# A feed-forward down projection computed in three passes of high and low parts, spread over the hidden pieces

**Trace summary.** How to read it: one execution, slowest core, us unless ns; L and a number is a source line. 1 busy time by engine, 2 the same in 40 slices (tenths; PEclk the granted TensorE clock), 3 DMA queues, 4 the chain that set the end, 5 groups by cost and what they waited for, 6 DMA issues and landing times. The chain is left out here.

```text
span 966.1 us, 16464 instructions
## 1 busy us (share of the span) xinstructions
PE 874.3 (90%) x5355; PEld 732.7 (76%) x5358; DVE 702.7 (73%) x1170; ACT 566.5 (59%) x1367; POOL 510.9 (53%) x401
## 2 busy tenths in 40 slices
PE   3899999999996788999999999999999856997997
PEld 2788898898886566788888888888888643775674
DVE  5878787877868887888888888888888545667411
ACT  3776757666753555677777776777776433553310
POOL 2667657756655003566676666666666427453000
PEclk9999999999997899999999999999999877998899
DMA  9110011011000001010101010000100002000001
GB/s 302 56 45 34 10 43 43 0 43 43 12 1 1 0 2 55 1 56 1 54 0 54 0 54 0 36 18 6 48 1 12 1 4 92 1 1 1 0 1 44
DMA packets 9205, 28.45 MB, mean 29 GB/s; under 512 B 1584, under 2 KB 6256, under 8 KB 6864
## 3 DMA queue, kind: packets, MB, share of 16 engines
q1 hardware_dynamic: 9168, 27.98, 8.3%
HBM read 26.93 MB, written 1.05 MB: 29 GB/s over the span
## 5 line engine op out<-in xcount | busy, mean ns | idle before, releaser
L155 PE MATMUL bank<-xT_hi,a_w_hi 128*128 128x512 f32 x256 | 111.8, 437 | 3.4 <-DVE xT_lo L146 3.4
L155 PE MATMUL bank<-xT_hi,a_w_lo 128*128 128x512 f32 x256 | 102.3, 400 | 0.0
L155 PE MATMUL bank<-xT_lo,a_w_hi 128*128 128x512 f32 x256 | 102.1, 399 | 0.0
L1144 POOL TENSOR_TENSOR a_swapped<-a_swapped,rope 128x512 f32<-128x512 f32 x64 | 88.6, 1405 | 9.2 <-ACT a_swapped L1217 9.2
L155 PE MATMUL bank<-a_w_hi,xT_hi 128*128 128x256 f32 (+1 forms) x256 | 92.0, 360 | 1.3 <-DVE a_qT L1338 1.0
L404 POOL TENSOR_TENSOR a_swapped<-a_swapped,rope 128x512 f32<-128x512 f32 x32 | 49.1, 1535 | 75.7 <-ACT a_swapped L507 75.7
L155 PE MATMUL bank<-a_w_lo,xT_hi 128*128 128x256 f32 (+1 forms) x256 | 86.4, 338 | 0.0
L155 PE MATMUL bank<-a_w_hi,xT_lo 128*128 128x256 f32 (+1 forms) x256 | 86.4, 337 | 0.0
L1125 POOL TENSOR_TENSOR a_w_lo<-a_w_raw,a_w_hi 128x512 fp32r<-128x512 f32 (+1 forms) x30 | 48.1, 1603 | 30.7 <-ACT a_w_hi L1210 30.7
L116 POOL TENSOR_TENSOR ln_rstd<-ln_var_eps,ln_power 128x4 f32<-128x4 f32 x12 | 13.2, 1106 | 90.4 <-DVE ln_var_eps L110 80.9
L155 PEld LDWEIGHTS bank<-xT_hi,a_w_hi 128*128 128x128 f32 x256 | 48.9, 191 | 14.9 <-DVE a_qT L1338 4.7
(11 more groups left out here) (227 smaller groups left out, 2798.0 us busy)
## 6 DMA issues: line engine op xcount, KB each, us to landing
a_w_raw<-in_w SPq DMA_DIRECT2D x8, 1280.0 KB, 5.5
a_w_raw<-in_w SPq DMA_DIRECT2D x8, 1024.0 KB, 4.8
x_ffn_w<-in_ffn_w SPq DMA_DIRECT2D x2, 1024.0 KB, 10.9
x<-in_x SPq DMA_DIRECT2D x1, 1024.0 KB, 5.8
ctx<-in_ctx SPq DMA_DIRECT2D x1, 1024.0 KB, 18.0
out<-x SPq DMA_DIRECT2D x1, 1024.0 KB, 4.5
f_gate_int<-in_ffn_gate SPq DMA_DIRECT2D x1, 704.0 KB, 4.3
f_up_int<-in_ffn_up SPq DMA_DIRECT2D x1, 704.0 KB, 5.6
```

Of the source, the lines that this page charges most:

```text
L155: last = pe.matmul(out, w, x, start=(kts[0] == 0 and i == 0), stop=(kts[-1] == KT - 1 and i == len(passes) - 1))
L1144: pool.tensor_tensor(sw, sw, rope1[:, 1:2, :].to_broadcast([128, HB, S]), ALU.mult).then_inc(sine_done, 1)
```

**Timings so far.**

- time, median of 3 runs: 967.37 us (967.13 to 969.77)
- the profiled execution, its own time: 967.84 us
- span of that execution's trace: 966.1 us
- TensorE busy: 874.3 us (90%)
- VectorE, ScalarE, GpSimd busy: 702.7, 566.5, 510.9 us
- TensorE busy, 900 to 950 us of the span: 48.3 of 50 us
- VectorE, ScalarE, GpSimd busy in the same stretch: 11.5, 9.3, 0.0 us
- granted TensorE clock, 890 to 900, 900 to 910, 910 to 950 us: 0.50, 0.89, 1.00

**Computes.**

```python
def _layernorm(x, axis=-1, eps=1e-05):
    m = jnp.mean(x, axis=axis, keepdims=True)
    v = jnp.var(x, axis=axis, keepdims=True)
    return (x - m) / jnp.sqrt(v + eps)

def _L1_ffn_ref(x, wq_gate, s_gate, wq_up, s_up, wq_down, s_down):
    def _qlinear(x, wq, scale):
        W = (wq.astype(jnp.float32) - 128.0) * scale[:, None]
        return jnp.einsum('bsd,hd->bsh', x, W)
    gate = jax.nn.silu(_qlinear(x, wq_gate, s_gate))
    up = _qlinear(x, wq_up, s_up)
    return _qlinear(gate * up, wq_down, s_down)
...
x = x + _L1_ffn_ref(_layernorm(x, axis=-1), L1_ffn_wq_gate, L1_ffn_s_gate,
                    L1_ffn_wq_up, L1_ffn_s_up, L1_ffn_wq_down, L1_ffn_s_down)
```

**Change tried.** The down projection of `swiglu` gets operands split into a high and a low part in F32R, as the gate and up products have them. ScalarE copies each hidden piece into its high part and VectorE subtracts to get the low part; GpSimd does the same for the down weights at the start of `swiglu`. TensorE runs three matmuls (high x high, high x low, low x high) in place of one float32 matmul. It does so one hidden piece at a time, two units behind the gate and up products, into four sums that stay open (two token groups of 128 in each of two banks) until the sixth piece.

```diff
--- before.py
+++ after.py
@@ -1930,12 +1930,21 @@
             w_hi, w_lo, s_in = ({n: kept[k.format(n)] for n in names} for k in ("{}_hi", "{}_lo", "s_{}"))
             d_w = kept["d_w"]
             gate = [sb(f"gate_act{i}", [128, HN]) for i in range(2)]
-            hidden = sb("hidden", [128, len(HC), HN])
+            hidden = [sb(f"hidden{i}", [128, HN]) for i in range(2)]
+            hidden_hi = sb("hidden_hi", [128, len(HC), HN], F32R)
+            hidden_lo = sb("hidden_lo", [128, len(HC), HN], F32R)
+            d_hi = sb("down_w_hi", [128, len(HC), D], F32R)
+            d_lo = sb("down_w_lo", [128, len(HC), D], F32R)
             PROJ, YY = banks[0:4], banks[4:8]
 
             projected = sem("f1_projected")
             silu_done = sem("f1_silu")
             gated = sem("f1_gated")
+            hidden_high = sem("f1_hidden_hi")
+            hidden_low = sem("f1_hidden_lo")
+            down_high = sem("f1_down_hi")
+            down_low = sem("f1_down_lo")
+            downed = sem("f1_downed")
             summed = sem("f1_summed")
             added = sem("f1_added")
             units = [(c, m) for c in range(2) for m in range(len(HC))]
@@ -1944,10 +1953,24 @@
                 @block.gpsimd
                 def _(pool):
                     norm.pool(pool, 5, 1)
+                    last = len(HC) - 1
+                    pool.wait_ge(ffn1_down_ready, 2)
+                    pool.tensor_copy(d_hi[:, 0:last, :], d_w[:, 0:last, :]).then_inc(down_high, 1)
+                    pool.tensor_copy(d_hi[0:HC[-1], last, :], d_w[0:HC[-1], last, :]).then_inc(down_high, 1)
+                    pool.wait_ge(down_high, 2)
+                    pool.tensor_tensor(d_lo[:, 0:last, :], d_w[:, 0:last, :], d_hi[:, 0:last, :].bitcast(F32), ALU.subtract).then_inc(down_low, 1)
+                    pool.tensor_tensor(d_lo[0:HC[-1], last, :], d_w[0:HC[-1], last, :], d_hi[0:HC[-1], last, :].bitcast(F32), ALU.subtract).then_inc(down_low, 1)
 
                 @block.scalar
                 def _(act):
                     norm.scalar(act, 3, 0)
+                    def hidden_copy(u):
+
+                        r, m = HC[units[u][1]], units[u][1]
+                        act.wait_ge(gated, u + 1)
+                        if u >= len(HC):
+                            act.wait_ge(downed, u - len(HC) + 1)
+                        act.activation(hidden_hi[0:r, m, :], hidden[u % 2][0:r, :], ACT.Copy).then_inc(hidden_high, 1)
                     for u, (c, m) in enumerate(units):
                         r = HC[m]
                         if u == 2:
@@ -1957,29 +1980,44 @@
                             act.wait_ge(gated, u - 1)
                         act.activation(gate[u % 2][0:r, :], PROJ[2 * (u % 2)][0:r, :], ACT.Silu,
                                        scale=s_in["gate"][0:r, m:m + 1]).then_inc(silu_done, 1)
+                        if u:
+                            hidden_copy(u - 1)
+                    hidden_copy(len(units) - 1)
 
                 @block.vector
                 def _(dve):
                     def residual(j):
-                        dve.wait_ge(summed, j + 1)
+                        if j % 2:
+                            dve.wait_ge(downed, (j // 2 + 1) * len(HC))
+                        else:
+                            dve.wait_ge(summed, j // 2 + 1)
                         xs = x[:, 2 * j:2 * j + 2, :]
                         dve.tensor_tensor(xs, xs, YY[j][:, :].rearrange("p (b n) -> p b n", b=2), ALU.add).then_inc(added, 1)
                     norm.vector_stats(dve, 5, 1)
                     norm.vector_low(dve, 2, 0)
                     norm.vector_apply(dve, 5, 1)
+                    def hidden_rest(u):
+
+                        r, m = HC[units[u][1]], units[u][1]
+                        dve.wait_ge(hidden_high, u + 1)
+                        dve.tensor_tensor(hidden_lo[0:r, m, :], hidden[u % 2][0:r, :], hidden_hi[0:r, m, :].bitcast(F32), ALU.subtract).then_inc(hidden_low, 1)
                     for u, (c, m) in enumerate(units):
                         r = HC[m]
                         if u == 2:
                             norm.vector_low(dve, 2, 1)
                         dve.wait_ge(projected, 2 * u + 2)
                         dve.wait_ge(silu_done, u + 1)
-                        if c and m == 0:
-                            dve.wait_ge(summed, 2)
-                        dve.scalar_tensor_tensor(out=hidden[0:r, m, :], in0=PROJ[2 * (u % 2) + 1][0:r, :], scalar=s_in["up"][0:r, m:m + 1],
+                        if u >= 2:
+                            dve.wait_ge(hidden_high, u - 1)
+                            dve.wait_ge(hidden_low, u - 1)
+                        dve.scalar_tensor_tensor(out=hidden[u % 2][0:r, :], in0=PROJ[2 * (u % 2) + 1][0:r, :], scalar=s_in["up"][0:r, m:m + 1],
                                                  in1=gate[u % 2][0:r, :], op0=ALU.mult, op1=ALU.mult).then_inc(gated, 1)
-                        if c and m == 1:
+                        if u:
+                            hidden_rest(u - 1)
+                        if u == len(HC) + 2:
                             for j in range(2):
                                 residual(j)
+                    hidden_rest(len(units) - 1)
                     for j in range(2, 4):
                         residual(j)
 
@@ -1987,6 +2025,24 @@
                 def _(pe):
                     norm.tensor(pe, 5, 0)
                     pe.wait_ge(ffn1_lo_done, 2)
+                    def project_down(u):
+
+                        c, k = units[u]
+                        r, last_k = HC[k], len(HC) - 1
+                        pe.wait_ge(hidden_low, u + 1)
+                        if u == 0:
+                            pe.wait_ge(down_low, 2)
+                        for j in range(2 * c, 2 * c + 2):
+                            for b in range(2):
+                                t0 = (2 * (j % 2) + b) * S
+                                passes = ((hidden_hi, d_hi), (hidden_hi, d_lo), (hidden_lo, d_hi))
+                                for i, (h, w) in enumerate(passes):
+                                    last = pe.matmul(YY[j][:, b * D:(b + 1) * D], h[0:r, k, t0:t0 + S], w[0:r, k, :],
+                                                     start=(k == 0 and i == 0 and b == 0), stop=(k == last_k and i == len(passes) - 1 and b == 1))
+                            if j == 2 * c + 1:
+                                last.then_inc(downed, 1)
+                            elif k == last_k:
+                                last.then_inc(summed, 1)
                     for u, (c, m) in enumerate(units):
                         r, cols = HC[m], slice(c * HN, (c + 1) * HN)
                         if m == 0:
@@ -1999,16 +2055,10 @@
                             split_product(pe, PROJ[2 * (u % 2) + i][0:r, :],
                                           lambda kt: w_hi[n][:, kt, m * 128:m * 128 + r], lambda kt: w_lo[n][:, kt, m * 128:m * 128 + r],
                                           lambda kt: norm.hi[:, kt, cols], lambda kt: norm.lo[:, kt, cols]).then_inc(projected, 1)
-                        if m == len(HC) - 1:
-                            pe.wait_ge(gated, (c + 1) * len(HC))
-                            pe.wait_ge(ffn1_down_ready, 2)
-                            for j in range(2 * c, 2 * c + 2):
-                                for b in range(2):
-                                    t0 = (2 * (j % 2) + b) * S
-                                    for k, rk in enumerate(HC):
-                                        last = pe.matmul(YY[j][:, b * D:(b + 1) * D], hidden[0:rk, k, t0:t0 + S], d_w[0:rk, k, :],
-                                                         start=(k == 0), stop=(k == len(HC) - 1))
-                                last.then_inc(summed, 1)
+                        if u >= 2:
+                            project_down(u - 2)
+                    project_down(len(units) - 2)
+                    project_down(len(units) - 1)
 
 
         def store(st):
```

**Effect.** The kernel now needs 0.92% less time.

With the change the kernel takes 958.96 us, median of 6 runs (956.73 to 961.4), against 967.38 us (966.59 to 969.77) before: a ratio of 0.9908, with a 95% interval of 0.9889 to 0.9927.

The account below looks back on a forecast made before the run. TensorE was taken to set the last network's time: 7.0 us arithmetic + 1.6 waits - 0.3 at the end = 8.3 us, less 0.5 for side engines, leaves 7.8 us; forecast 959.6 us, range 957.8 to 962.5.

Parts of the forecast that it names:

- 1.3 us for the waits: TensorE's 0.82 us wait ahead of each half's down projection goes, 1.6 us for both, less 0.3 us at the end.
- 7.0 us for the arithmetic: Down projection in the last network: three F32R matmuls replace each float32 one, gaining 3.5 us a half, 7.0 us for both.
- That price of 0.50 us: Cost of one float32 down matmul, from 12.00 us for the 24 of a half.
- 72 x 0.118 = 8.5 us a half: New down projection: 72 F32R matmuls at an earlier stage's 0.118 us step, 8.5 us instead of 12.0.
- the loss at the tail: At the end, earlier pieces' down products, 2.8 us, nearly cover the last piece's multiply, copy and subtraction; 0.3 us given back.
- 0.5 us for the side engines: GpSimd's weight split slows VectorE's normalisations, which can delay the second half's transposes or first pieces; 0.5 us taken off.
- way to the other side: Each down matmul waits out its 0.19 us weight load: 13.7 us a half, kernel 969.5 us; chance of over 0.3% slower 0.03.

**Why the prediction was right, and what it had wrong underneath.**

The forecast of 959.6 us, faster by 7.8 us, came out at 958.96 us, faster by 8.4 us. TensorE sets the end of this stage, and its work on the path became shorter. What the change is worth there, from the two chains of waits: the down projection took 24.01 us and takes 17.8 us, 6.2 us less; the two waits of 0.82 us ahead of it are gone, 1.6 us; the 120 gate and up products behind the first 24 took 11.21 + 16.99 = 28.20 us and take 28.10, 0.1 us less. Together that is 7.9 us. Another 0.5 us between the two profiles belongs to no part of the change: the first 24 products took 7.91 us before and 7.43 after because the clock rose earlier (0.89 granted between 900 and 910 us before, 0.96 after). The kernel before with nothing but the order of its down matmuls altered had 7.48 there. The chain of before has these products in the rows

```profile
897.58 7.91 PE bank L155 x24
...
930.38 16.99 PE bank L155 x72
```

**The main cause is a shorter path on TensorE, 4.5 us of it by the new place and order and 3.3 us by the cheaper arithmetic; the forecast put nearly all on the arithmetic.** With the new place and plain float32 operands the down projection took 21.15 us in place of 24.01, and the two waits were gone, 2.9 + 1.6 = 4.5 us; the three passes then made 17.8 us of the 21.15. The forecast had 1.3 us for the waits and 7.0 us for the arithmetic, from 0.50 us for a float32 matmul to 3 x 0.118 us. That price of 0.50 us is the step that failed. A float32 matmul of 256 columns costs 0.43 us: with the new place and plain float32 operands four of them took 1.73 us, and that kernel took 962.48 us, already 4.9 us faster. From there the three passes bring 3.5 us more (3.3 us in the chains), which fits 48 x (0.432 - 3 x 0.119) = 3.6 us. Three F32R passes are thus 17% cheaper than one float32 matmul, not 29%. The Trainium skill, "FP8 and Floating Point Precision", section "TensorE Precision Notes", says that true float32 takes four passes through the array; 0.432 / 0.119 = 3.6 passes' time here, which agrees roughly.

**Most of the rest of the 0.50 us was the short piece.** The hidden width of 704 leaves a last piece of 64 rows, and each visit of TensorE to 64-row weights and back costs about 0.4 us. The old order made four visits in a half, and the forecast's average of 12.00 us / 24 had them in the price of the arithmetic. With the old float32 code and the 64-row matmuls of a half done together at its end, the down projection fell from 12.00 to 10.82 us a half, and the kernel took 964.45 us, a ratio of 0.9976 (0.9961 to 0.9991) with no other change. That is 2.35 of the 2.9 us. The other 0.5 us went with the two waits, which cost more than the gap of 0.82 us: the same 72 F32R matmuls took 9.07 us behind a wait and 8.80 us without one, and the float32 down projection 10.82 us behind a wait and 21.15 / 2 = 10.6 us without. The new loop makes one visit in each half because it goes piece by piece.

**The sum of the new passes was a little short.** The forecast had 72 x 0.118 = 8.5 us a half; the trace has 17.8 us for both, 8.9 each, since the one visit that is left in each half and a short wait in the tail stand in it. That the total still came out is in part luck. The old 12.00 us a half were real, and since the new order also does away with most visits to the short piece, the wrong price did little harm to the sum; and the down projection, forecast at 7.0 - 0.3 = 6.7 us with the loss at the tail, gained 6.2 us, which the unspent 0.5 us for the side engines made good.

**The waits went as forecast, for a slightly different reason.** The forecast let the next unit's products fill the gap. That is enough but not needed: with the three passes at the end of each half, taken piece by piece, the kernel took 958.11 us, the change's time within the intervals, because five earlier pieces cover the work on the last. The order by pieces is needed: with the same passes at the same spot, but after a wait for the whole half, the kernel took 965.89 us. Each wait was then 2.2 us, and in its one profiled execution the second was followed by some 3.5 us at half the clock, 1.5 us lost. At the tail the forecast gave back 0.3 us; the trace has a step of 0.28 us (947.84 to 948.12 us) and one of 0.22 us behind it where 0.12 us is normal, 0.26 us lost.

**The 0.5 us for the side engines was not spent.** The forecast took it off for VectorE's normalisations, slowed by GpSimd's split of the weights. The slowing came, the payment did not. The four normalisations took 5.27 us beside the split and 1.37 us without it; TensorE had no wait behind them. The Trainium skill, "GPSIMD Engine Reference", section "1. Specifications", says that GpSimd shares its SBUF interfaces with VectorE and contends with VectorE instructions that run in a two-port mode or have two SBUF inputs. This trace shows VectorE slowed beside GpSimd; no run here shows by which port or mode. That TensorE and not the splitting paces the stage is shown by the run with one pass left out: 48 matmuls fewer at 0.119 us should give 953.3 us, and it took 953.5 us with all splitting still there, and with one wait of 0.5 us at the tail.

**The forecast's way to the other side did not come.** It had each matmul wait out its weight load of 0.19 us. The matmuls step at 0.119 us with loads of 0.19 us each, and a load starts along with the matmul ahead of it (both at 946.64 us). Where the number of rows changes it starts later: the first load of 64 rows at 949.74 us, 0.20 us behind the start of the matmul ahead of it.

**What to carry to other kernels.**

An average price taken from a stretch holds whatever else lies in that stretch. Before it is called the price of an operation, look at the single steps for one that stands out, and for what changes there: here it was the change to a short piece, four times in a half. Where a width leaves a short last piece, do its matmuls for all sums together, and take open sums piece by piece, so that the earlier pieces cover the work on the last; neither order adds a matmul.

**What the runs showed of the hardware that was not expected.**

- A change between weights of 128 and of 64 rows costs TensorE two steps that are 0.1 us longer, so a visit to a short piece and back costs about 0.4 us, in float32 and in F32R alike: 0.22 us in place of 0.12 for F32R matmuls of 256 columns, and records of float32 matmuls that start 0.31 and 0.32 us apart (920.43, 920.74, 921.06 us in the kernel before) in place of 0.21.
- After a wait TensorE needs about 0.25 us more for the same matmuls than without one: 9.07 against 8.80 us for 72 F32R matmuls. The first step is 0.22 us and not 0.12.
- An idle stretch of 2.2 us between two busy ones was once followed, 1.3 us into the new work, by some 3.5 us at the lower clock level (0.57 granted on average between 950 and 954 us, 0.50 between 950.7 and 953.8 us), and once, a half earlier in the same execution, by nothing. Waits of 0.82 us showed no fall in any trace here.
- The moment at which the clock rises at the start of this stage differs by some tenths of a microsecond between executions: the first 24 products took 7.40 to 7.48 us in six traces and 7.91 us in the one of before.
